# Decay exponents of a gated delta layer: one matmul with constant weights for four heads, and the causal mask as a factor

**Profile.** One profiled execution on the slowest core, in us unless ns is written; L12 is line 12 of the kernel. 1 busy time (PEld: TensorE's weight loads), 2 busy tenths in 40 slices (PEclk: granted clock), 3 DMA queues, 4 the chain that ended last, 5 costly groups with the idle time before them and its releaser, 6 DMA issues.

```text
span 838.3 us, 15450 instructions
## 1 busy us (share of the span) xinstructions
PE 680.5 (81%) x5845; PEld 570.4 (68%) x5845; DVE 469.4 (56%) x1810; ACT 385.7 (46%) x605; POOL 278.8 (33%) x247
## 2 busy tenths in 40 slices
PE   3788789999998899988989998887988745339970
PEld 2667678888777789966777987757877623327750
DVE  4254934795893587867745867586475513301114
ACT  2586435777454575754444766451434321022320
POOL 3445004552311254344114542531121230124663
PEclk9999868999998799999977999998799975557995
DMA  8002120002031000020400001105022200031124
GB/s 268 26 2 63 54 43 1 1 2 58 7 92 18 0 2 14 5 49 27 108 2 1 14 1 27 33 8 110 1 68 80 70 5 1 13 72 12 15 19 107
DMA packets 74885, 31.44 MB, mean 38 GB/s; under 512 B 49283, under 2 KB 70604, under 8 KB 74812
## 3 DMA queue, kind: packets, MB, share of 16 engines
q1 hardware_dynamic: 70844, 28.26, 13.4%
q0 software_dynamic: 3968, 2.20, 2.0%
HBM read 18.47 MB, written 13.35 MB: 38 GB/s over the span
## 4 chain that ended last, share of the span: by engine, by line
PE 53%; DVE 14%; issue 12%; POOL 7%; ACT 7%; DMA 5%; SPq 1%; POOLq 0%; DVEq 0%; ACTq 0%
PE ps L567 17%; PE ps L535 4%; PE ps L628 4%; POOL slots L498 4%; PE ps L609 3%; PE ps L902 3%; PE ps L714 2%; DVE blk_t L1628 2%; DVE prod L1621 2%; DMA y_rows<-kT,tok_e 2%; PE ps L704 2%; PE ps L1088 1%; PE ps L1076 1%; PE ps L975 1%; DVE uo L1506 1%
## 5 line engine op out<-in xcount | busy, mean ns | idle before, releaser
L420 POOL TENSOR_TENSOR kn<-kn,ekb 128x512 f32<-128x512 f32 x24 | 25.4, 1060 | 182.8 <-DVE ekb L1469 94.8
L401 POOL TENSOR_TENSOR of<-oss,mhalf 128x4 f32<-128x4 f32 x32 | 32.3, 1010 | 128.5 <-DVE oss L1532 128.5
L401 POOL TENSOR_TENSOR st<-st,mhalf 128x4 f32<-128x4 f32 x20 | 20.7, 1033 | 119.1 <-DVE st L1728 95.7
L1097 ACT ACTIVATE uo<-ps 128x512 f32<-128x512 f32 x56 | 33.4, 597 | 57.5 <-PE ps L567 57.0
L628 PE MATMUL ps<-const,att 128*128 128x128 f32 x256 | 54.8, 340 | 0.0
L1621 DVE TENSOR_TENSOR prod<-kn,blk_t 128x126 f32<-128x126 f32 (+35 forms) x244 | 49.5, 242 | 4.8 <-DMA kn<-n_blocks 4.8
L522 POOL DMA_INDIRECT y_rows<-kT,tok_e x24 | 36.3, 1512 | 42.1 <-DVE kT L1885 28.3
L1495 DVE SCALAR_TENSOR_TENSOR uo<-uo,of,gate_sb 128x128 f32<-128x128 f32 x128 | 47.5, 432 | 4.9 <-POOL of L401 3.4
L1628 DVE TENSOR_TENSOR blk_t<-blk_t,prod 128x126 f32<-128x126 f32 (+35 forms) x244 | 49.8, 243 | 0.1
L427 POOL TENSOR_TENSOR att<-att,br 128x512 f32<-128x512 f32 x32 | 33.7, 1052 | 46.4 <-ACT att L1151 46.4
L628 PEld LDWEIGHTS ps<-const,att 128*128 128x128 f32 x256 | 45.9, 224 | 2.8
(11 more groups left out here) (240 smaller groups left out, 1876.7 us busy)
## 6 DMA issues: line engine op xcount, KB each, us to landing
n_blocks<-Nm SPq DMA_DIRECT2D x16, 128.0 KB, 3.1
kn<-n_blocks SPq DMA_DIRECT2D x4, 512.0 KB, 3.3
t_blocks<-blk_t SPq DMA_DIRECT2D x4, 512.0 KB, 3.8
tt_blocks<-gate_sb SPq DMA_DIRECT2D x4, 512.0 KB, 3.9
TT<-tt_blocks SPq DMA_DIRECT2D x16, 128.0 KB, 3.5
Nm<-in_L_ffn_w SPq DMA_DIRECT2D x1, 2048.0 KB
kn<-in_L_ffn_w SPq DMA_DIRECT2D x8, 256.0 KB
uo<-t_blocks SPq DMA_DIRECT2D x12, 128.0 KB, 2.6
```

What stands on the lines that cost most here:

```text
L401: pool.tensor_tensor(out_ap, in_ap, mhalf[:, 0:n], ALU.pow).then_inc(done, 1)
L1097: A(out_ap, in_ap, ACT.Copy).then_inc(done, 1)
```

**Timings so far.**

- time before, median of 3: 833.19 us (827.95 to 834.95)
- profiled execution: 840.32 us, its span 838.3 us
- PE busy: 680.5 us (81%), 5845 matmuls
- PEld busy: 570.4 us (68%)
- DVE busy: 469.4 us (56%)
- ACT busy: 385.7 us (46%)
- POOL busy: 278.8 us (33%), 247 instructions
- chain that ended last: PE 53%, DVE 14%, issue 12%, POOL 7%, ACT 7%, DMA 5%

**Task.**

```python
q = l2norm(silu(h @ Wq)); k = l2norm(silu(h @ Wk)); v = silu(h @ Wv)
beta = sigmoid(h @ Wb)
g = -exp(A_log) * softplus(h @ Wa + dt_bias)
S = S * exp(g_t)                       # state, 128 x 128
delta = (v_t - k_t @ S) * beta_t
S = S + outer(k_t, delta)
o_t = q_t @ S * scale
```

**Patch.**

`decay_cols` fills `att` with g times the inclusive triangle `le` in place of the strict one `gt`. `decay` is one matmul with the constant `gt` as weights and the whole 128 x 512 tile as moving data, where there were, for each head, a bf16 matmul that put a large negative number above the diagonal and an fp32 matmul with the tile as weights. The exponent is now 0 where it was very negative, and the mask comes in through the row factors: a new GpSimd operation, `mask_beta`, writes `le` times `br` into the unit's part of `Nm`, and `decay_beta` multiplies `att` with that. In GpSimd's step `mask_beta` stands behind `key_decay` and ahead of `value_scale` and `decay_beta`. The two bf16 constants and the copies that made them are gone, with their semaphore; `base_ok` is folded into `fills_ok`.

```diff
@@ GpSimd
-                pool.tensor_tensor(heads(att[:, slot(kb, m)]), bc(gt.unsqueeze(1), [P, HG, P]),
+                pool.tensor_tensor(heads(att[:, slot(kb, m)]), bc(le.unsqueeze(1), [P, HG, P]),
                                    bc(g_all[:, kb % 2, unit(m)].unsqueeze(2), [P, HG, P]),
                                    ALU.mult).then_inc(sm["gm_ok"], 1)
...
+            def mask_beta(kb, m):
+                pool.wait_ge(*after("br_ok", kb, NU, m))
+                pool.tensor_tensor(Nm[:, unit(m), :], bc(le.unsqueeze(1), [P, HG, P]),
+                                   bc(br[:, kb % 2, unit(m)].unsqueeze(2), [P, HG, P]), ALU.mult).then_inc(sm["mb_ok"], 1)
+
             def decay_beta(kb, m):
-                pool.wait_ge(*after("br_ok", kb, NU, m))
                 pool.wait_ge(*after("dt_exp", kb, NU, m))
-                pool.tensor_tensor(heads(att[:, slot(kb, m)]), heads(att[:, slot(kb, m)]),
-                                   bc(br[:, kb % 2, unit(m)].unsqueeze(2), [P, HG, P]),
+                pool.wait_ge(*after("mb_ok", kb, NU, m))
+                pool.tensor_tensor(att[:, slot(kb, m)], att[:, slot(kb, m)], flat_unit(Nm, m),
                                    ALU.mult).then_inc(sm["dtb_ok"], 1)
...
                 if kb < B and 1 <= m <= NU and m - 1 < NU - 2:
                     key_decay(kb, m - 1)
+                if kb < B and 1 <= m <= NU:
+                    mask_beta(kb, m - 1)
                 if b >= 0 and s < NU - 2:
                     value_scale(b, s + 2)
@@ TensorE
-                for h in range(HG):
-                    mm(ps[EB][:, hs(h)], ident_h[:], neg_h[:], start=True, stop=False, skip_group_check=True)
-                    last = mm(ps[EB][:, hs(h)], att[:, slot(kb, m), hs(h)], le, start=False, stop=True, skip_group_check=True)
-                last.then_inc(sm["e_ps"], 1)
+                mm(ps[EB][:], gt, att[:, slot(kb, m)], start=True, stop=True).then_inc(sm["e_ps"], 1)
@@ VectorE
-            dve.tensor_copy(ident_h[:], ident).then_inc(sm["consts_ok"], 1)
-            dve.tensor_copy(neg_h[:], const[:, C_NEG:C_NEG + P]).then_inc(sm["consts_ok"], 1)
```

More of the change, by code:

```diff
@@ L102, in decoder_kernel @@
         iota8 = const[:, C_IOTA:C_IOTA + E]
-        ident_h, neg_h = sb("ident_h", [P, P], BF16), sb("neg_h", [P, P], BF16)
         ones = sb("ones", [P, P])
@@ L199, in decoder_kernel @@
         HP, TRU, QSG, KT, KS, OT, AU, EB = range(8)
-        names = """ld_const ld_wk ld_w1 ld_misc ld_xattn zeroed emptied consts_ok fills_ok base_ok
+        names = """ld_const ld_wk ld_w1 ld_misc ld_xattn zeroed emptied fills_ok
         setup_ps setup_cp setup_blk setup_done
         ssh_ok rh_ok h_ready hT_ps hT_ok gates_ps u_exp gate_step eg_ps eg_ok neg_ok
-        k_ps k_act k_sq br_ok kT_ps kT_ok gm_ok e_ps dt_exp dtb_ok kd_ok kk_ps n_ok kse_ok rn_ok
+        k_ps k_act k_sq br_ok kT_ps kT_ok gm_ok e_ps dt_exp dtb_ok mb_ok kd_ok kk_ps n_ok kse_ok rn_ok
         n_stored n_back t_ok tt_ok t_stored tt_stored t_back tt_back t_zero blk_clean
@@ L506, in _ @@
             pool.memset(empty[:, TOK:4 * ROW:ROW], NO_TOKEN).then_inc(sm["zeroed"], 1)
-            pool.memset(base[:], 0.0).then_inc(sm["base_ok"], 1)
+            pool.memset(base[:], 0.0).then_inc(sm["fills_ok"], 1)
             pool.memset(TT[:], 0.0).then_inc(sm["zeroed"], 1)
@@ L591, in head_eg @@
                 if b == 0:
-                    pe.wait_ge(sm["consts_ok"], 2)
                     pe.wait_ge(sm["fills_ok"], 3)
@@ L1864, in _ @@
                     setup_b()
-            dve.wait_ge(sm["base_ok"], 1)
+            dve.wait_ge(sm["fills_ok"], 4)
             between(-1)
```

**Outcome.** Change in run time: +1.2%.

The changed kernel took 842.25 us (median of 4 runs, 841.49 to 845.07) against 834.07 us for the kernel before on the same chip: a ratio of 1.0115, 95% interval 1.0072 to 1.0158. It is slower by 1.1%, where 10 us less had been forecast.

A forecast was written before the change was run, and what follows sets the result against it. TensorE was taken to set the pace where the change acts. Terms of -10.3 (steps), -1 (inversion's levels) and +0.2 (first batch) gave about -11 us, cut by a tenth to -10: 823 us, range 817 to 830 us.

The forecast's parts named there:

- The new matmul costs what the key projection costs: Decay on TensorE: one 512-column matmul at 0.86 us replaces 1.35 us of matmuls, saving 0.49 us a unit.
- The steps are bound by TensorE: Steps of the three later batches: TensorE's chain has no gap, so 21 units at 0.49 us save 10.3 us.
- The tenth taken off: Reduction of the about 11 us saving to 10 us, because shorter steps will sometimes run into ScalarE or VectorE.
- GpSimd has room for 32 more products: Later batches: products of about 1.04 us fit, since TensorE holds the Gram product; a 0.6 to 0.7 us delay fits.
- The strongest way to the other side: GpSimd's order delays the Gram product 0.6 us a unit, some 15 us against 11 saved; kernel ends at 837 us.
- a chance of 0.05 for over 1% slower: Whole kernel: faster by over 1% had a chance of 0.63, within 1% 0.32, slower by over 1% 0.05.
- The first batch comes out even: First batch: 0.6 us lost for each of four units, 2.5 us, against about 2.3 us saved by shorter matmuls.
- The three units among the inversion's levels give 1 us: Three units lying among the inversion's levels, outside the later batches' steps, save perhaps another 1 us.

The follow-up runs named there:

- the matmul alone: Changed kernel without the product le times br, row factors multiplied in as before, causal mask left out; 825.11 us against 835.54 us for the kernel before, ratio 0.9874.
- the product alone: Kernel before with only GpSimd's new product and the dense factor product added, mask and fp32 matmuls kept; ratio 1.0137 to the kernel before.

**Why the prediction was wrong.**

The change was to save TensorE 0.49 us for each of 32 units, with the added GpSimd product hidden in that engine's idle time, and the kernel was to take 823 us. It took 842.25 us against 834.07.

**The main cause.** The added 128x512 product on GpSimd holds up VectorE. VectorE's output gating works from SBUF tile to SBUF tile, and while GpSimd multiplies 128x512 tiles, one gating operation gets through for each GpSimd product. Four of them take 1.13 us with nothing beside them, 2.70 us under the two products of the kernel before, and 3.92 us under the unbroken row of products after. Over the run the gating's busy time went from 47.5 to 61.9 us, and the steps of the three later batches from 197.8 to 209.1 us. Two kernels show that it is what GpSimd moves, and not only how long it is busy: both leave the mask out and multiply the row factors in as before. With a 128x4 power of the same 1.06 us in the product's place the steps took 195.8 us and the kernel 0.9966 of the time before; with the 128x512 product in place but unused, 206.4 us and 1.0039.

The Trainium skill, "SBUF — State Buffer", section "Who interferes with whom", states that a VectorE instruction with two SBUF inputs contends with a GpSimd instruction that reads SBUF, and that one with at most one SBUF input outside the two-port modes does not. For the 128x512 products the trace agrees: in the changed kernel 87 gating operations that no such product overlapped took 344 ns in the mean and the 41 others 968 ns, while the same operation with one operand in PSUM took 338 and 333 ns. For the 128x4 power, which reads SBUF too, it does not: in the kernel with the small operation the 27 gating operations beside it alone took 341 ns in the mean.

**The budget of the steps.** Each kernel differs from the one above it in one thing; the three in the middle also leave the mask out. Times in us, the granted clock behind each:

| kernel | three stretches of six steps | sum |
|---|---|---|
| before | 60.4 (1.00), 68.3 (0.98), 69.1 (0.98) | 197.8 |
| the single matmul alone | 58.3 (1.00), 67.1 (0.97), 66.7 (0.97) | 192.1 |
| GpSimd held 1 us more for each unit, moving little | 58.1 (1.00), 69.1 (0.98), 68.5 (0.98) | 195.8 |
| 128x512 tiles moved in that time | 63.3 (1.00), 72.1 (0.98), 70.9 (0.95) | 206.4 |
| factor product with a dense second tile: the changed kernel | 64.2 (1.00), 74.1 (0.95), 70.9 (0.98) | 209.1 |

So -5.7, +3.8, +10.5 and +2.8 us make the measured 11.4. In the first column, where the clock was full in all five, the terms are -2.1, -0.2, +5.2 and +0.9 us. The tiles moved are the largest term either way; the price of GpSimd's order and that of the dense tile are not settled by single traces.

Point by point:

- *The new matmul costs what the key projection costs, 0.86 us in the chain for 1.35 before.* Right: both have rows of 1.02 us in the timeline, and TensorE is busy 17.0 us less (32 x 0.49 = 15.7).
- *The steps are bound by TensorE, so 21 units give 10.3 us.* Half right; this term was too large. That TensorE's chain had no gap was true, but a second loop lay close behind it: key activation, square, sums, right-hand side, gating, output sum, square of the output, next key activation, over ScalarE and VectorE. With the matmul alone the steps gave 5.7 us for the 8.8 that their 18 units should have given; a step whose gating took 2.71 us went from 10.18 to 10.14 us. The tenth taken off for this was too little.
- *GpSimd has room for 32 more products, since the Gram product waits for TensorE, and so they cost nothing in the later batches.* This is the step that failed. The room was there for GpSimd's own consumers: the Gram product's idle time for GpSimd over the run was 25.7 us before and 23.1 us after. But the question put was only who waits for GpSimd's results. Nobody waits on a semaphore for the new product beside the factor product; what it costs shows up as longer instructions of another engine. The trace before already had it: the same gating at 1.13 us and at 2.70 us, the longer one always with GpSimd products beside it.
- *The strongest way to the other side: the added products delay the Gram product by their place in GpSimd's order, and the kernel takes 837 us.* The side was the right one, the way at most in part: a small operation in the same place cost 3.8 us in the steps and left the kernel at 0.9966 of the time before. The larger part came by a way that was not named, and a chance of 0.05 for over 1% slower was too small.
- *The first batch comes out even, 2.5 us lost and 2.3 gained.* It lost 3.3 us (root of the norms at 74.77 us for 71.50). The gain can be had: with the single matmul and the mask matmuls put back, and no added product, this point came at 69.68 us. With the matmul alone it came at 72.05 us; that kernel's Gram products ran 1.1 us ahead at the third unit (39.08 us for 40.17) and 0.5 us behind at the sixth (60.44 for 59.90), and between 44 and 50 us its granted clock was 0.72 where the kernel before had 1.00. With the small operation in the product's place it came at 74.36 us, so GpSimd's order may cost what was forecast or more. How much of the 3.3 us is order and how much the clock stays open: from 34 us to the root the clock was 1.00 before, 0.92 in the changed kernel and 0.90 with the small operation.
- *The three units among the inversion's levels give 1 us.* That stretch gave 5.6 us, but no claim rests on it: with the product alone, which leaves TensorE's work as before, it gave 9.1 us. It moves from run to run with the clock: 8.9 us between 0.81 and 0.92 in the first such stretch, told below.

**What to carry to other kernels.**

Before work is moved to GpSimd, look not only for who waits for its results, but for VectorE instructions between SBUF tiles that run beside it: compare the longest and the shortest of one form in the timeline, and see what GpSimd does during the long ones. Idle time of GpSimd was not free here, where VectorE was near the loop. And when one engine's chain is without gaps, find the second longest loop before taking the whole saving: here the second loop left 5.7 us of 8.8. And a whole time that comes out as forecast does not show that its terms did: with the matmul alone the kernel took 825.11 us against 835.54, about what was forecast for the change, with only 5.7 us of it from the steps.

**What the hardware showed that was not expected.**

- A VectorE product of one SBUF tile with a column of factors is held by GpSimd's products as well: four took 0.86 us alone and 3.72 us under 128x512 products. The Trainium skill, "SBUF — State Buffer", "Who interferes with whom", counts `tensor_scalar` among what can use the shared ports in a two-port mode; the trace agrees as far as it goes, since it does not show the mode.
- A GpSimd power on 128x4 elements takes 1.06 us but lets the gating pass: 0.34 us for each operation beside it, as with nothing there.
- GpSimd's 128x512 product takes 1.04 us in the first batch with one operand a broadcast column, 1.27 us with two dense tiles.
- The inversion and projections come out differently from run to run, with the granted clock. The first such stretch has the same matmuls (741 records in both) in the kernel before and in the one with the product alone, here from the table of stretches (us, PE, PEld, DVE, ACT, POOL busy, then the granted clock):

```profile
71.50:144.03 72.53, 62.57 (x741) 53.22 (x742) 42.09 (x174) 32.60 (x50) 17.14 (x13) 0.81 0.21 47
```

```profile
74.50:138.10 63.60, 56.02 (x741) 47.75 (x742) 42.91 (x174) 32.62 (x51) 18.79 (x14) 0.92 0.23 53
```

8.9 us apart at a clock of 0.81 and 0.92 of the full 2.4 GHz: as much as the whole effect of the change (8.2 us). A reading of single traces has to leave such stretches out.
